# Second norm taken half by half in an attention and mixture-of-experts layer: DVE order, half chunks of the up products, a Newton step in two stages

## The chip, the cores and the metric

The kernel runs on 8 cores of one Trainium2 chip. Each core takes 512 tokens of its own (4 tiles of 128 tokens, 256 channels); two cores share a sequence of 1024 tokens, and each of them reads all of it for the keys and values. The cores don't talk to each other. The metric is the device time of the slowest core, in microseconds. The engines are named PE (TensorE), PEld (its weight load), DVE (VectorE), ACT (ScalarE), POOL (GpSimd) and SP (the DMA queue).

## The reference

```python
def _layernorm(x, axis=-1, eps=1e-05): ...          # no gain, no bias

def _L0_attn_ref(x, ...):                           # 16 heads of 16 channels
    q = softmax(x @ Wq.T + bq, over a head's 16 channels)
    k = softmax(x @ Wk.T + bk, over the tokens)
    state = einsum('bhnd,bhne->bhde', k, v); out = einsum('bhnd,bhde->bhne', q, state)
    out = (out - mu) * rsqrt(var + EPS) * ln_g + ln_b
    return out @ Wo.T + bo

def _L0_ffn_ref(h, ...):
    # router: sigmoid scores, best 2 of 4 groups, best 4 experts, normalised, times 2.5
    routed = sum over 16 experts of combine[:, e] * (relu(x2 @ wu.T) ** 2 @ wd.T)
    shared = relu(x2 @ shared_up.T) ** 2 @ shared_down.T     # 512 inner channels
    return routed + shared

x = x + _L0_attn_ref(_layernorm(x), ...)
x = x + _L0_ffn_ref(_layernorm(x), ...)
```

## The kernel before, in words

Every engine has its program written out by hand, in order; semaphores join them. Nothing is placed by a scheduler. A product of two fp32 matrices is made of three passes on split operands (high by high, low by high, high by low); names ending in `_hi` and `_lo` are those parts. ACT makes a high part, DVE or POOL the low part (raw minus high).

**Attention, up to `fold` and `project`.** `state_out(c)` on DVE (lines 874 and 876) finishes the state of one channel half; PE then transposes it (`state_turn`), multiplies it with the queries (`attend`, into two PSUM banks for token tiles 0, 1 and 2, 3), and folds it into the output weights. `project(c, t)` makes the output product of channel half c for token tile t, three matmuls each.

**The norms.** All go through `ln_var` (aggregate, add EPS), `ln_root` on ACT (logarithm, exponential: a rough 1/sqrt) and `ln_norm` on DVE: a Newton step in three small instructions (lines 801, 802, 804), each waiting for the one ahead of it, and for the shifted norms a fourth (809). The groups are x0, x1, x2 (first norm), o0, o1 (attention output), f0, f1 (second norm); index 0 is token tiles 0 and 1, index 1 is tiles 2 and 3. `residual(j)` (907) adds the product of a half to x, `f_stats`, `f_apply` (813 on DVE, 649 on ACT), `f_turn(j)` (PE, 448), `f_high(j)` (ACT, 654) and `f_low(j)` (DVE, 927) bring a half of the normed tokens to channel-major high and low parts.

**The feed-forward part.** It has 20 chunks of 128 inner channels: 4 of the shared expert, 16 of the experts. `up(j)` is the up product of a chunk for all 512 tokens (6 matmuls of 512 columns, line 496), `up_by_half(h, chunks)` the same for 256 tokens (6 matmuls of 256 columns), used for the first EARLY = 3 chunks. `down(j)` is 6 matmuls into banks 5 and 6 (538). `gate(j)` makes the router's logits of a half (461). `gate_exponent` (ACT, 691) starts the routing on DVE: lines 933 to 980, a chain of small instructions, the last of which (980) gives the weights. Then PE turns them (`g_turn`, 479) and spreads two experts' rows over the partitions (`g_rows`, 487); ACT copies them out (`g_out`, 696, `g_rows_copy`, 700). The rows of the other 14 experts go through DRAM: SP stores them and loads them back broadcast (265, 271). `down(0)` waits for both row copies, since its banks are those of the spreading. On ACT `relu(j)`, `square(j)` (660, 670, 674) make y of a shared chunk; for an expert's chunk DVE does it (`weigh`, 997 and 1001) and ACT copies (674); `y_low` (1008) is DVE's. From chunk 8 on PE alternates `up(s)` and `down(s - 4)`.

**Splitting the weights.** SP loads two chunks at a time into four slots (`f_load`, 254); ACT makes the high part (`f_split_hi`, 643), POOL the low part (`f_split_lo`, 1101). A load from the fifth on waits until POOL has split the two chunks that lie in its slot: `f_load(7)` waits for chunks 6 and 7. On SP the eight loads stand ahead of the store and the broadcast loads of the experts' rows:

```python
            for load in range(8):
                f_load(load)
            sp.wait_ge(gT_out, 1)
            sp.dma_start(g_dram, g_chan).then_inc(g_saved, 16)
            for n in range(2):
                g_load(n)
            f_load(8)
            f_load(9)
```

## Time and profile before

| what | value |
|---|---|
| median of 3 runs | 114.75 us (114.59 to 115.89) |
| the profiled execution's own time | 114.92 us |
| span of its slowest core (core 2) | 113.1 us, the other cores 111.5 to 113.0 |
| busy: PE, DVE, ACT, POOL | 91%, 69%, 45%, 32% of the span |
| granted PE clock by core, 0 to 7 | 1.000, 0.995, 0.985, 0.985, 0.985, 1.000, 1.000, 0.985 |

Times are from the start of the span of core 2. A clock of 1.0 is 2.4 GHz, 0.5 is 1.2 GHz. In a timeline row the first number is the start, the second the time from the first start to the last end of the instructions in the row; what stands in brackets is the idle time ahead of it and what ended it.

### The profile page before, as it was taken

The page shows a single profiled execution, that of the slowest core. Times are in us where ns is not written, and L with a number is a line of the kernel's source. Part 1 is how long each engine was busy: PE and PEld are TensorE (multiplying, and loading weights), DVE is VectorE, ACT ScalarE, POOL GpSimd, SP SyncE. Part 2 cuts the span into 40 slices and gives each one's busy share as a digit, 9 for nine tenths or more (in the row PEclk, how much of TensorE's full clock was granted, in tenths as well). Part 3 has the DMA queues.
Part 4 walks back from the last instruction along what each step waited for, and adds up shares of the span by engine and source line. Part 5 has one row for each costly group of instructions (what it writes and reads, how often), then busy time and mean ns, then how long its engine had stood idle before and what let it go on. Part 6 is the DMA issues. An engine that isn't in the chain of part 4 may idle for free.

```text
span 113.0 us, 1714 instructions; the slowest of 8 cores (111.5 to 113.1 us)
## 1 busy us (share of the span) xinstructions
PE 102.9 (91%) x590; PEld 88.8 (79%) x590; DVE 78.2 (69%) x203; ACT 50.9 (45%) x107; POOL 36.4 (32%) x35
## 2 busy tenths in 40 slices
PE   6947999999998797999969999999999999999970
PEld 6944789879997796889948888888888888888850
DVE  0299997897945799742886390999777777777340
ACT  4046327679765231526787943347433322222100
POOL 0004540469799900000000467075754400000000
PEclk9999589999999999999999999999999999999999
DMA  2899997000602574000000089999346000000004
GB/s 76 178 254 289 324 293 265 13 0 6 183 0 29 174 210 145 4 0 0 6 0 0 12 129 170 275 238 345 151 128 244 0 0 0 0 6 0 0 0 186
DMA packets 4072, 12.24 MB, mean 108 GB/s; under 512 B 592, under 2 KB 848, under 8 KB 3680
## 3 DMA queue, kind: packets, MB, share of 16 engines
q1 hardware_dynamic: 3920, 12.06, 38.1%
q8 instruction: 5, 0.08, 0.3%
q10 hardware_dynamic: 144, 0.07, 0.2%
q14 instruction: 3, 0.02, 0.1%
HBM read 11.57 MB, written 0.56 MB: 107 GB/s over the span
## 4 chain that ended last, share of the span: by engine, by line
PE 73%; DVE 17%; DMA 4%; ACT 2%; issue 2%
PE bank L538 24%; PE bank L496 20%; PE bank L305 7%; PE bank L377 7%; DMA x_tok<-x 4%; PE bank L334 3%; PE bank L461 2%; PE bank L487 2%; DVE x_tok L907 2%; PE bank L295 1%; DVE stats L898 1%; DVE stats L820 1%; PE bank L424 1%; DVE x_tok L1088 1%; PE bank L369 1%
## 5 line engine op out<-in xcount | busy, mean ns | idle before, releaser
L1101 POOL TENSOR_TENSOR w_lo<-raw_f,w_hi 128x512 fp32r<-128x512 f32 x20 | 25.7, 1293 | 39.9 <-ACT w_hi L643 39.8
L674 ACT ACTIVATE xT_hi<-bank 128x512 fp32r<-128x512 f32 x20 | 12.0, 601 | 25.4 <-DVE bank L1001 23.7
L1008 DVE TENSOR_TENSOR xT_lo<-bank,xT_hi 128x512 fp32r<-128x512 f32 x20 | 13.6, 683 | 2.7 <-ACT xT_hi L674 2.6
L496 PE MATMUL bank<-f_hi,w_hi 128*128 128x512 f32 (+1 forms) x46 | 13.3, 370 | 0.0
L496 PE MATMUL bank<-f_hi,w_lo 128*128 128x512 f32 (+1 forms) x46 | 12.9, 362 | 0.0
L496 PE MATMUL bank<-f_lo,w_hi 128*128 128x512 f32 (+1 forms) x46 | 12.9, 362 | 0.0
L538 PE MATMUL bank<-xT_hi,w_hi 128*128 128x512 f32 x40 | 12.6, 392 | 0.0
L538 PE MATMUL bank<-xT_hi,w_lo 128*128 128x512 f32 x40 | 12.5, 390 | 0.0
L538 PE MATMUL bank<-xT_lo,w_hi 128*128 128x512 f32 x40 | 12.5, 389 | 0.0
L643 ACT ACTIVATE w_hi<-raw_f 128x512 fp32r<-128x512 f32 x20 | 12.2, 626 | 0.0
L1001 DVE SCALAR_TENSOR_TENSOR bank<-bank,e_chan 128x512 f32<-128x512 f32 x16 | 11.2, 699 | 0.5
L288 PE MATMUL bank<-ones_c 128*128 128x128 f32 x66 | 9.6, 312 | 1.1 <-DVE eps_c L1012 1.1
L288 PEld LDWEIGHTS bank<-ones_c 128*128 128x128 f32 x66 | 9.3, 227 | 1.1 <-DVE eps_c L1012 1.1
L997 DVE SCALAR_TENSOR_TENSOR e_chan<-bank,xn 128x512 f32<-128x512 f32 x8 | 5.5, 688 | 5.7 <-DMA xn<-g_dram 2.9
L496 PEld LDWEIGHTS bank<-f_lo,w_hi 128*128 128x128 f32 x46 | 8.2, 188 | 1.4
L496 PEld LDWEIGHTS bank<-f_hi,w_lo 128*128 128x128 f32 x46 | 8.2, 188 | 1.4
L496 PEld LDWEIGHTS bank<-f_hi,w_hi 128*128 128x128 f32 x46 | 8.0, 189 | 1.1
L538 PEld LDWEIGHTS bank<-xT_hi,w_hi 128*128 128x128 f32 x40 | 7.4, 188 | 1.7 <-ACT xn L700 0.3
L538 PEld LDWEIGHTS bank<-xT_hi,w_lo 128*128 128x128 f32 x40 | 7.5, 188 | 1.6
L538 PEld LDWEIGHTS bank<-xT_lo,w_hi 128*128 128x128 f32 x40 | 7.5, 188 | 1.6
L377 PE MATMUL bank<-e_tok,xn 128*128 128x128 f32 x64 | 7.7, 277 | 0.2 <-ACT e_tok L632 0.2
L997 DVE SCALAR_TENSOR_TENSOR e_chan<-bank,e_tok 128x512 f32<-128x512 f32 x8 | 5.5, 689 | 3.4 <-PE bank L496 3.4
(143 smaller groups left out, 169.4 us busy)
## 6 DMA issues: line engine op xcount, KB each, us to landing
raw_f<-weights SPq DMA_DIRECT2D x10, 512.0 KB, 9.7
e_tok<-g_dram SPq DMA_DIRECT2D x2, 1024.0 KB, 8.5
x_tok<-x SPq DMA_DIRECT2D x4, 256.0 KB, 5.3
xn<-g_dram SPq DMA_DIRECT2D x1, 1024.0 KB, 9.1
xn<-g_dram SPq DMA_DIRECT2D x1, 512.0 KB, 7.2
out<-x_tok SPq DMA_DIRECT2D x2, 256.0 KB, 2.3
row_c<-rows SPq DMA_DIRECT2D x1, 392.0 KB, 8.7
raw_k<-weights SPq DMA_DIRECT2D x1, 256.0 KB, 5.8
```

Source lines behind the costliest of these rows:

```text
L288: pe.matmul(bank[:, at, 0:P], ones_c[:], ones_c[:], start=True, stop=True)
L305: mm = pe.matmul(bank[:, K_BANK[h][c], :], w[:, at:at + P], a[:, k, h * TOK:(h + 1) * TOK], start=first, stop=last)
L334: mm = pe.matmul(dst, a[:, k, t * P:(t + 1) * P], w[:, w_at + k * C:w_at + (k + 1) * C], start=first and n == 0, stop=n == 3 * KC - 1, ski ...
L377: mm = pe.matmul(bank[:, XE_BANK[c][k], c * P:(c + 1) * P], xn[:, t, k * P:(k + 1) * P], e_tok[:, t, c * P:(c + 1) * P], start=t == 0, sto ...
L496: mm = pe.matmul(bank[:, HID_BANKS[j % len(HID_BANKS)], tokens], w[:, at:at + P], a[:, k, tokens], start=n == 0, stop=n == 3 * KC - 1)
L538: mm = pe.matmul(bank[:, DOWN_BANKS[c], :], w[:, col:col + P], part[:, j % HB, :], start=j == 0 and n == 0, stop=j == CH - 1 and n == 2)
L643: a.activation(w_hi[:, f_columns(j)], f_raw(j), ACT.Copy).then_inc(f_w_hi, 1)
L674: a.activation(y_hi[:, j % HB, :], y, ACT.Copy).then_inc(y_hi_done, 1)
L997: v.scalar_tensor_tensor(out=u[:, j % HB, :], in0=hid, scalar=0.0, in1=g_of(e), op0=ALU.max, op1=ALU.mult).then_inc(weighed, 1)
L1001: v.scalar_tensor_tensor(out=bank[:, Y_BANKS[j % YR], :], in0=hid, scalar=0.0, in1=u[:, j % HB, :], op0=ALU.max, op1=ALU.mult).then_inc(ro ...
L1008: v.tensor_tensor(y_lo[:, j % HB, :], bank[:, Y_BANKS[j % YR], :], y_hi[:, j % HB, :].bitcast(F32), ALU.subtract).then_inc(y_lo_done, 1)
L1101: g.tensor_tensor(w_lo[:, f_columns(j)], f_raw(j), w_hi[:, f_columns(j)].bitcast(F32), ALU.subtract).then_inc(f_w_lo, 1)
```

## The change

The second norm (o0, o1, f0, f1) is reordered: DVE takes the variance of half 0 through to `f_apply(0)` with the steps for half 1 in between, and PE projects tiles 0 and 1 for both channel halves ahead of tiles 2 and 3. The residual's transposes (`x1_turn`) move from ahead of `f_turn(0)` to behind `f_turn(1)`. EARLY is 4: four chunks are taken by half, the first of each half ahead of `gate` of that half. The low part of f is waited for only ahead of the third pass. The gate's logits go to bank 1 and the idle matmuls to bank 7. The Newton step is one instruction for each token tile (r1*r1*(-(var+EPS)/2), with three operands of one column) and one for the group, in place of three dependent ones. On POOL three splits move ahead of the addition of the constant row (line 1135 before, 1140 after), and that addition waits for the state. AHEAD is 5, so the splits of chunks 6 and 7 move on ACT from the attention part into the feed-forward loop.

```diff
-LN_GROUPS = {..., "o0": (8, 10), "o1": (10, 12), "f0": (12, 14), "f1": (14, 16)}
+LN_GROUPS = {..., "o0": (8, 10), "f0": (12, 14), "o1": (10, 12), "f1": (14, 16)}
-EARLY = 3
-AHEAD = 6
+EARLY = 4
+AHEAD = 5
-GATE_BANK = 7
+GATE_BANK, WARM_BANK = 1, 7
@@ tensor @@
-            def up_product(j, tokens):
+            def up_product(j, tokens, lo_ready=0):
                 for w, a in ((w_hi, f_hi), (w_lo, f_hi), (w_hi, f_lo)):
+                    if a is f_lo and lo_ready:
+                        pe.wait_ge(fT_lo, lo_ready)
...
-            for c in range(KC):
-                for t in range(OWN):
-                    project(c, t)
-            warm(9, GATE_BANK)
+            for h in range(2):
+                for c in range(KC):
+                    for t in (2 * h, 2 * h + 1):
+                        project(c, t)
+            warm(12, WARM_BANK)
+            f_turn(0)
+            warm(2, WARM_BANK)
+            up_by_half(0, range(1))
+            gate(0)
+            up_by_half(0, range(1, EARLY))
+            f_turn(1)
             for c in range(KC):
                 x1_turn(c)
-            f_turn(0)
-            warm(6, GATE_BANK)
-            gate(0)
-            up_by_half(0, range(1))
-            f_turn(1)
-            up_by_half(0, range(1, EARLY))
+            up_by_half(1, range(1))
             gate(1)
-            up_by_half(1, range(EARLY))
+            up_by_half(1, range(1, EARLY))
...
             g_rows(1)
-            up(EARLY + 3)
             down(0)
@@ scalar @@
-            f_split_hi(6)                       # ahead of the copies of the turned queries
...
-            f_split_hi(7)                       # ahead of fold_high(0)
...
             ln_root("o0")
+            ln_root("f0")
             ln_root("o1")
-            ln_root("f0")
...
                     relu(ahead)
+                if j == 2:
+                    f_split_hi(6)
                 square(j)
@@ vector @@
-                done(v.tensor_scalar(root[:, 3, lo:hi], mv[:, lo:hi, 1], EPS, None, ALU.add))
+                done(v.tensor_scalar(root[:, 3, lo:hi], mv[:, lo:hi, 1], EPS, -0.5, ALU.add, ALU.mult))
...
-                then(v.tensor_tensor(r[:, 2], r[:, 1], r[:, 1], ALU.mult))
-                then(v.scalar_tensor_tensor(out=r[:, 2], in0=r[:, 2], scalar=-0.5, in1=r[:, 3], op0=ALU.mult,
-                                            op1=ALU.mult))
+                for n in range(hi - lo):
+                    one = slice(n, n + 1)
+                    last = v.tensor_scalar(r[:, 2, one], r[:, 1, one], r[:, 1, one], r[:, 3, one], ALU.mult, ALU.mult)
+                then(last)
...
             ln_var("o0")
-            o_stats(1)
             fold_low(1)
             ln_norm("o0")
-            ln_var("o1")
             residual(0)
             f_stats(0)
             ln_var("f0")
+            o_stats(1)
+            ln_var("o1")
+            ln_norm("f0")
+            f_apply(0)
             ln_norm("o1")
             residual(1)
-            ln_norm("f0")
-            f_apply(0)
+            f_low(0)
             f_stats(1)
             ln_var("f1")
-            f_low(0)
@@ gpsimd @@
+            for j in range(3, EARLY + 2):
+                f_split_lo(j)
             pool.wait_ge(row_done, 1)
+            pool.wait_ge(state_done, KC)
             g.tensor_tensor(x_const, x_tok[:, 0:OWN, :], ..., ALU.add).then_inc(const_done, 1)
-            for j in range(3, CH):
-                if j == 7:
-                    pool.wait_ge(state_done, KC)
+            for j in range(EARLY + 2, CH):
                 f_split_lo(j)
```

**Place 1, ACT, from `square(1)` to the copy of the second spread row.** L643 (before) and L642 (after) are `f_split_hi`, L660 and L659 are `relu`, L670, L674 and L669, L673 are `square`, L700 and L699 the spread rows' copies. Before:

```order
61 L674 ACTIVATE xT_hi<-bank 128x512 [waits squared]
62 L660 ACTIVATE e_chan<-bank 128x512 [waits hid_full] x2
63 L670 ACTIVATE bank<-e_chan 128x512 [waits y_lo_done,relu_done]
64 L674 ACTIVATE xT_hi<-bank 128x512 [waits squared]
65 L696 ACTIVATE raw_k<-bank 16x512 [waits gT_full]
66 L700 ACTIVATE xn<-bank 128x512 [waits g_rows_full]
67 L643 ACTIVATE w_hi<-raw_f 128x512 [waits f_in0]
68 L670 ACTIVATE bank<-e_chan 128x512 [waits y_lo_done,relu_done]
69 L674 ACTIVATE xT_hi<-bank 128x512 [waits squared]
70 L700 ACTIVATE xn<-bank 128x512 [waits g_rows_full]
```

After:

```order
59 L673 ACTIVATE xT_hi<-bank 128x512 [waits squared]
60 L659 ACTIVATE e_chan<-bank 128x512 [waits hid_full] x2
61 L642 ACTIVATE w_hi<-raw_f 128x512 [waits f_in3]
62 L669 ACTIVATE bank<-e_chan 128x512 [waits y_lo_done,relu_done]
63 L673 ACTIVATE xT_hi<-bank 128x512 [waits squared]
64 L695 ACTIVATE raw_k<-bank 16x512 [waits gT_full]
65 L699 ACTIVATE xn<-bank 128x512 [waits g_rows_full]
66 L642 ACTIVATE w_hi<-raw_f 128x512 [waits f_in3]
67 L669 ACTIVATE bank<-e_chan 128x512 [waits y_lo_done,relu_done]
68 L673 ACTIVATE xT_hi<-bank 128x512 [waits squared]
69 L699 ACTIVATE xn<-bank 128x512 [waits g_rows_full]
```

Row 61 is new there: the split of chunk 6 stands behind the two relus and ahead of the square that waits for DVE's `y_lo_done`. Row 66 was the split of chunk 8 (f_in0) and is now that of chunk 7 (f_in3).

**Place 2, PE, from the second half's transposes to the second half's gate.** L448 is `f_turn(1)`, L471 `x1_turn`, L461 `gate(1)`, L496 (before) and L498 (after) the up products by half. Before:

```order
110 L448 MATMUL bank<-ident_c,q_tok 128x128 [waits fn_dve]
111 L448 MATMUL bank<-ident_c,q_tok 128x128 [waits fn_act]
112 L448 MATMUL bank<-ident_c,q_tok 128x128 x2
113 L496 MATMUL bank<-f_hi,w_hi 128x256 [waits f_w_hi,f_w_lo,fT_lo,fT_hi]
114 L496 MATMUL bank<-f_hi,w_hi 128x256
115 L496 MATMUL bank<-f_hi,w_lo 128x256 x2
116 L496 MATMUL bank<-f_lo,w_hi 128x256 x2
117 L496 MATMUL bank<-f_hi,w_hi 128x256 [waits f_w_lo,f_w_hi]
118 L496 MATMUL bank<-f_hi,w_hi 128x256
119 L496 MATMUL bank<-f_hi,w_lo 128x256 x2
120 L496 MATMUL bank<-f_lo,w_hi 128x256 x2
121 L461 MATMUL bank<-gate_parts,f_hi 128x32 [waits fT_lo,gate_lo,gate_hi]
```

After:

```order
124 L448 MATMUL bank<-ident_c,q_tok 128x128 x2
125 L471 MATMUL bank<-ident_c,x_tok 128x128 [waits x1_done]
126 L471 MATMUL bank<-ident_c,x_tok 128x128 x3
127 L471 MATMUL bank<-ident_c,x_tok 128x128 [waits x1_done]
128 L471 MATMUL bank<-ident_c,x_tok 128x128 x3
129 L498 MATMUL bank<-f_hi,w_hi 128x256 [waits f_w_lo,f_w_hi,fT_hi]
130 L498 MATMUL bank<-f_hi,w_hi 128x256
131 L498 MATMUL bank<-f_hi,w_lo 128x256 x2
132 L498 MATMUL bank<-f_lo,w_hi 128x256 [waits fT_lo]
133 L498 MATMUL bank<-f_lo,w_hi 128x256
134 L461 MATMUL bank<-gate_parts,f_hi 128x32 [waits fT_lo,gate_lo,gate_hi]
```

Between the transposes and the gate there stood two half chunks of the first half. Now all four of them stand ahead of the transposes, and behind them are eight transposes of the residual and one half chunk of the second half, whose last two matmuls wait for `fT_lo`.

**Place 3, POOL, from the splits of chunks 1 and 2 on.** L1101 (before) and L1103 (after) are splits, L1135 and L1140 the addition of the constant row. Before:

```order
16 L1101 TENSOR_TENSOR w_lo<-raw_f,w_hi 128x512 [waits f_w_hi] x2
17 L1133 TENSOR_TENSOR q_tok<-q_tok,q_sum 128x512 [waits q_sum_done]
18 L1133 TENSOR_TENSOR q_tok<-q_tok,q_sum 128x512
19 L1135 TENSOR_TENSOR x_tok<-x_tok,o_row 128x1024 [waits row_done]
20 L1101 TENSOR_TENSOR w_lo<-raw_f,w_hi 128x512 [waits f_w_hi] x4
21 L1101 TENSOR_TENSOR w_lo<-raw_f,w_hi 128x512 [waits f_w_hi,state_done]
```

After:

```order
16 L1103 TENSOR_TENSOR w_lo<-raw_f,w_hi 128x512 [waits f_w_hi] x2
17 L1135 TENSOR_TENSOR q_tok<-q_tok,q_sum 128x512 [waits q_sum_done]
18 L1135 TENSOR_TENSOR q_tok<-q_tok,q_sum 128x512
19 L1103 TENSOR_TENSOR w_lo<-raw_f,w_hi 128x512 [waits f_w_hi] x3
20 L1140 TENSOR_TENSOR x_tok<-x_tok,o_row 128x1024 [waits state_done,row_done]
21 L1103 TENSOR_TENSOR w_lo<-raw_f,w_hi 128x512 [waits f_w_hi] x14
```

The splits of chunks 3, 4 and 5 moved ahead of the addition, and the wait for the state moved from the split of chunk 7 to the addition. SP's order is unchanged.

## Rows read from the trace of the kernel before

**Rows 1.** Cores: span and mean granted clock, of two of the eight.

```profile
core 0: 111.9 us, clock 1.000
...
core 2: 113.1 us, clock 0.985
```

**Rows 2.** Chain that ended last, from the second gate on: start us, us, what.

```profile
52.51 1.05 PE bank L461 x8
...
53.58 0.29 ACT r_exp L691
...
59.23 0.24 DVE r_root L980
```

**Rows 3.** Timeline 60 to 65 us: from the first y_low to down(0).

```profile
60.16 0.60 ACT L670 ACTIVATE bank<-e_chan 128x512 f32<-128x512 f32 x1 [1.18 <-DVE xT_lo L1008]
...
64.50 0.30 PEld L538 LDWEIGHTS bank<-xT_hi,w_hi 128*128 128x128 f32 x2 [0.26 <-ACT xn L700]
```

**Rows 4.** Timeline near 9 us: end of the norm of group x1.

```profile
9.05 0.16 DVE L804 SCALAR_TENSOR_TENSOR root<-root 128x2 f32<-128x2 f32 x1
9.25 0.16 DVE L809 SCALAR_TENSOR_TENSOR root<-mv,root 128x2 f32<-128x2 f32 x1
9.32 0.73 DVE L813 TENSOR_SCALAR xn<-x_tok,mv,root 128x256 f32<-128x256 f32 x2
```

**Rows 5.** Timeline: DVE instructions with two SBUF inputs beside POOL's.

```profile
14.20 0.72 POOL L1119 TENSOR_SCALAR o_bias<-ones_c,col_c 128x128 f32<-128x128 f32 x2
...
14.62 0.31 DVE L804 SCALAR_TENSOR_TENSOR root<-root 128x4 f32<-128x4 f32 x1
...
31.25 2.36 POOL L1135 TENSOR_TENSOR x_tok<-x_tok,o_row 128x1024 f32<-128x1024 f32 x1
...
33.58 6.30 POOL L1101 TENSOR_TENSOR w_lo<-raw_f,w_hi 128x512 fp32r<-128x512 f32 x5
...
36.55 0.97 DVE L876 TENSOR_TENSOR state<-state,bv_heads 128x128 f32<-128x128 f32 x1
...
37.66 0.30 PE L410 MATMUL bank<-ident_c,state 128*128 128x128 f32 x1 [1.10 <-DVE state L876]
```

**Rows 6.** Timeline: the second norm's halves, from residual(0) to f_turn(1).

```profile
41.95 0.88 DVE L907 SCALAR_TENSOR_TENSOR x_tok<-bank,root,x_tok 128x256 f32<-128x256 f32 x2
...
47.89 0.69 DVE L927 TENSOR_TENSOR f_lo<-bank,f_hi 128x512 fp32r<-128x512 f32 x1 [0.43 <-ACT f_hi L654]
...
50.40 0.60 PE L448 MATMUL bank<-ident_c,q_tok 128*128 128x128 f32 x4
```

**Rows 7.** Timeline 54 to 59 us: relu(0), and relu(2) with relu(3), on ACT.

```profile
54.39 0.60 ACT L660 ACTIVATE e_chan<-bank 128x512 f32<-128x512 f32 x1 [0.53 <-PE bank L496]
...
57.90 1.08 ACT L660 ACTIVATE e_chan<-bank 128x512 f32<-128x512 f32 x2
```

**Rows 8.** Line 794 (variance and EPS), all seven: duration ns min, median, max.

```profile
L794 DVE TENSOR_SCALAR root<-mv x7: 169/170/323, 6.3 to 47.3; 128x2 f32<-128x2 f32 x6, 128x4 f32<-128x4 f32 x1
```

**Rows 9.** Timeline: the experts' rows from store to use, and a split.

```profile
61.88 0.33 SPq L271 DMA_DIRECT2D g_dram<-raw_k  x1
...
62.24 0.61 ACT L643 ACTIVATE w_hi<-raw_f 128x512 fp32r<-128x512 f32 x1
...
62.93 1.29 POOL L1101 TENSOR_TENSOR w_lo<-raw_f,w_hi 128x512 fp32r<-128x512 f32 x1 [23.05 <-ACT w_hi L643]
...
63.47 0.34 SPq L265 DMA_DIRECT2D xn<-g_dram  x1
...
69.47 0.69 DVE L997 SCALAR_TENSOR_TENSOR e_chan<-bank,xn 128x512 f32<-128x512 f32 x1 [1.54 <-DMA xn<-g_dram]
...
75.50 0.62 PE L538 MATMUL bank<-xT_hi,w_hi 128*128 128x512 f32 x2
```

**Rows 10.** PE's first transposes on core 2, then on core 0 (timeline of each).

```profile
8.90 0.54 PE L295 MATMUL bank<-ident_c,xn 128*128 128x128 f32 x2 [2.05 <-DVE xn L813]
...
8.42 0.55 PE L295 MATMUL bank<-ident_c,xn 128*128 128x128 f32 x2 [0.58 <-DVE xn L813]
```

More of the change, by code:

```diff
@@ L503, in up_by_half @@
                 pe.wait_ge(fT_hi, h + 1)
-                pe.wait_ge(fT_lo, h + 1)
                 for j in chunks:
@@ L507, in up_by_half @@
                     pe.wait_ge(*f_lo_done(j))
-                    mm = up_product(j, slice(h * 2 * P, (h + 1) * 2 * P))
+                    mm = up_product(j, slice(h * 2 * P, (h + 1) * 2 * P), h + 1)
                     if h == HALVES - 1:
@@ L775, in _ @@
             v = nc.vector
-            steps = [0]
+            steps, halved = [0], {}
             def done(instruction):
@@ L793, in ln_var @@
                 dve.wait_ge(var_ready, LN_ORDER[name] + 1)
-                done(v.tensor_scalar(root[:, 3, lo:hi], mv[:, lo:hi, 1], EPS, None, ALU.add))
+                done(v.tensor_scalar(root[:, 3, lo:hi], mv[:, lo:hi, 1], EPS, -0.5, ALU.add, ALU.mult))
+                halved[name] = steps[0]
             def ln_norm(name):
```

5 lines of the change are left out of this document (2 added, 3 removed).

## The prediction

> **What bounds the kernel now.** I read the cores first, then the chain that ended last, then the timeline around each place where the chain leaves PE. The slowest core is core 2, 113.1 us at a mean clock of 0.985, against 111.9 on core 0 at 1.000 [rows 1]; the difference is the start, to which I come back among the rivals. On the chain [rows 2] the time has three parts. Up to the second gate (`gate(1)`, which starts at 52.51) PE and the norms alternate. From the gate's end no PE work counts: the exponential at 53.58, the router's chain on DVE up to line 980 (59.23 to 59.47), PE's turning at 59.52. And from `down(0)` on PE runs dense to the end, up and down products with no wait: nothing that is done there earlier or later on another engine changes the end, as long as PE finds its data.
>
> The middle part is the one to look at closely. The chain prints PE from 59.52 on as if PE were the limit, but the timeline [rows 3] says that `down(0)` waited for ACT's copy of the second spread row, 0.26 us. ACT had been idle until `y_low` ended (1.18 us, until 60.16) and then ran square(2), the logits' copy, row copy, split, square(3), row copy with no gap. So `down(0)` at 64.50 is tied to the end of `gate(1)` by ACT and DVE, 64.50 - 52.51 = 11.99 us from the gate's start, and not by PE's own work, which fits in between with a wait at 59.5 already. PE products moved ahead of it gain nothing while this stands; only an earlier `gate(1)` does, or a shorter router.
>
> **The change, part by part.** The sum is made on core 2 of the profiled execution (span 113.1, own time 114.92, so 1.8 around the span; the median of the runs is 0.17 lower).
>
> *Newton step.* Dependent DVE instructions of this size start 0.20 us apart, independent ones 0.07 apart (804 to 809, 809 to 813) [rows 4]. Three dependent ones become two independent and one: 0.07 + 0.20 in place of 2 x 0.20 ahead of the last, so 0.13 less for each group of two tiles. Two such groups (x0, x1) lie on the path at the start: -0.25. The x2 group has PE work over it and gives nothing.
>
> *POOL.* Line 876 took 0.97 us for 128 columns and ended when a POOL split did; PE waited 1.10 us for it [rows 5]. The same happens in small at 14.62: an instruction of 0.16 us on two tiles' columns [rows 4] took 0.31, to the end of POOL's second instruction of the 0.72 us pair [rows 5]. So a DVE instruction with two SBUF inputs stands still until the POOL instruction that started ahead of it has ended. After the change POOL's three splits start where the addition does now, at 31.25, and take 6.30 / 5 = 1.26 us each, to 35.0, and the addition waits for 876 itself. 876 should then take about 0.27 (0.16, and 127 more columns at about 1 ns): -0.70 for everything behind it. The addition then ends about 2.4 us later, near 39.3, ahead of its reader `residual(0)`, which I put at 40.4; it costs nothing unless it slips by 1.1 us.
>
> *First half of the second norm.* `residual(0)` was ready only behind o_stats(1), the o1 variance and 18 projection matmuls; now it has neither ahead and needs 12 matmuls. Shifting the rows by -0.70 and taking out o_stats(1) (0.77) gives a start near 40.4 against 41.95 [rows 6]. Then f_stats and the variance (1.5), o_stats(1) with its variance (1.2, DVE would have been free for ln_norm some 0.8 us earlier), three dependent norm steps (0.5): `f_apply(0)` on ACT starts near 44.2, and after 2.6 us for it, the transposes, f_high and f_low, `f_low(0)` ends near 46.8 against 48.58 [rows 6]. That is 1.8 us earlier, a real gain at this point.
>
> *What eats it.* From there to `gate(1)` PE had: gate(0) 0.88, one half chunk 0.79, the transposes. Now [place 2] it has two matmuls of chunk 0 (0.24), gate(0) 0.88, three half chunks (0.79 + 2 x 0.72) ahead of `f_turn(1)`. With 0.14 from DVE to PE: 46.8 + 0.14 + 0.24 + 0.88 + 2.23 = 50.3, against 50.40 [rows 6]. The data for `f_turn(1)` is ready at 49.8, so PE is late there, not the norm. Behind it the path f_high, f_low, PE is as long as before, and the eight transposes (0.95) fit beside it, but two matmuls of chunk 0 (0.24) now stand between `fT_lo` and `gate(1)`. So `gate(1)` starts near 52.5 + 0.1 without the gain at the start, and near 52.4 with it: -0.1. I take 0.0, with -0.3 to +0.3 for the pieces.
>
> *The router meets a split.* Before, POOL was idle through the whole router, 23.05 us up to 62.93 [rows 9]. Now ACT splits chunk 6 right behind relu(3) [place 1]. From relu(0) to relu(3)'s end takes 57.90 + 1.08 - 54.39 = 4.59 us [rows 7]; relu(0) waited for PE before, and no longer does, since chunk 0 stands ahead of `gate(1)`. It starts at the exponential's end, 53.87, or a little ahead (the rows overlap by 0.1). Relus end at 58.46, the split takes 0.61 and POOL starts 0.08 after its end (62.85 to 62.93) [rows 9]: 59.15 at the latest. 58.95 if ACT's instructions overlap: two relus take 1.08 in place of 2 x 0.60 [rows 7], so 0.1 is saved behind relu(3), and 0.1 behind the exponential. Line 980 starts at 59.23 [rows 2] and has two SBUF inputs. So POOL is first, by 0.08 to 0.28 us, and holds it for its 1.29 us [rows 9]: 980 ends at 60.4 to 60.6 in place of 59.47. The cost is +0.9 to +1.1, all of it on the tie to `down(0)`; where POOL comes second it is 0.0. Nothing covers it: PE waits for the turning, ACT for `y_low`. I take +1.0, for the margin has the same sign at both ends.
>
> The variance's `tensor_scalar`, with one SBUF input, took 0.17 us in all places but one, where a POOL split ran beside it and it took 0.32 [rows 8]. In the change the one of o0 stands beside the long addition, so up to 0.15 is inside the 0.3 above. The Trainium skill (SBUF — State Buffer, section Who interferes with whom) counts a tensor_scalar in a 2-port mode among those that stand until the other's end; by that it would be held up to 0.4 us there, and the sum would be 0.3 higher.
>
> *PE products.* One more chunk (1.37 us) is done ahead of the turning. It fills a wait of PE's and makes another: after the turning PE has one chunk and the second spread row, ready near 63.9, and waits about 1.5 us for ACT's copy at 65.5. Gain 0.0. The other edits (banks, number of idle matmuls, ln order on ACT) cost nothing: PE idles there.
>
> *SP.* `f_load(7)` waits for the split of chunk 7, which was done at 40 us and now follows the first row copy on ACT: its split stands where chunk 8's stood (62.24, now +1.0), so POOL ends at 62.93 + 1.29 + 1.0 = 65.2. SP is in order, so the store of the experts' rows goes from 61.88 to 65.5 and the first broadcast load from 63.47 to 67.1 [rows 9], 3.6 us later. DVE's weigh of chunk 6 waited until 69.47 for it and will start near 73.1 to 74; behind it on DVE is `y_low(5)`, which ends 2.0 us after its start, near 76. It is read by the third pass of `down(5)`, 75.50 + 0.9 + the 1.0 of above = 77.4 [rows 9]. So it is hidden by about 1.4 us. Later chunks gain 0.8 us of slack each, since DVE needs 1.9 us and PE 2.7 us a chunk.
>
> Sum: 0.0 + 1.0 = +1.0 on the span, 114.1, own time 115.9; less 0.17 for the median: **115.7 us**.
>
> **The rivals.**
>
> *The split misses the router.* POOL starts behind 980, or 980 isn't held. For: the margin is 0.06 at the narrow end. Against: both times hang on the same exponential, so they don't drift apart. It gives 114.7, no change.
>
> *The start keeps its clock.* On core 2 PE waited 2.05 us for the first transposes and then ran at 1.2 GHz from 11 to 14.5 us; core 0 waited 0.58 and kept 2.4 GHz [rows 1, 10]. From the first transpose to the end core 2 takes 104.2 us, core 0 (first transpose at 8.42) 103.5: the price is 0.7. The Newton step shortens the wait by 0.13 only, and by the clocks four cores were slowed so (0.985); all four must be spared. It gives 115.0, and 113.9 to 114.0 together with the case above. The same cause could speak against the change later on: PE's two new waits (1.9 us ahead of the turning, 1.5 ahead of `down(0)`) are like core 2's. If the clock falls there and `down` runs at 1.2 GHz for as long as on core 2, half of 3.5 us is lost, 1.75: 117.4.
>
> By the Trainium skill (TensorE: Matmul & The Clock Gate, section HAM oscillation) a long idle gap of PE brings the low clock back, and it speaks against both new waits; this trace agrees at the start of the slow cores only.
>
> *The experts' rows come late (slower).* The place is `down(5)`, by way of weigh(6) and `y_low(5)` on DVE. The first broadcast load took 69.47 - 63.47 = 6.0 us to its use [rows 9]. Now `f_load(7)`'s 512 KB, as many as its own, are ahead of it. If each takes the half of the 6.0 that is not start and landing, that is +0 to +3 us; if the load takes 3.5 us longer, weigh(6) starts at 76.6, `y_low(5)` ends at 78.6 and its reader, then ready at 77.4, is 1.2 us late; with the same again at the next load 2.1: 117.8. It decides once the load takes about 2 us more than before.
>
> *The order doesn't take effect.* The rows of places 1 to 3 exclude that: each engine's order is as written.
>
> **How the numbers follow.** Forecast (router held, gate unmoved) 0.50 at 115.7; the split misses 0.20 at 114.7; the start's clock, alone or with it, 0.14 at 113.9 to 115.0; rows late 0.09 at 117.8, clock lost later 0.07 at 117.4. The range leaves out the lower end of the third, below 113.7, and the upper parts of the last two, above 117.3. A change of 2% (2.3 us: below 112.45 or above 117.05) is about what a measurement of this kernel can tell from none: faster 0.04, same 0.82, slower 0.14.
>
> **What would show it.** Line 980's successor should show about 1.2 us in place of 0.24, ending with POOL's split of chunk 6; 876's successor about 0.27; `gate(1)` within 0.3 of 52.5; the wait ahead of `down(0)` named after ACT's row copy, 1 us or more; weigh of chunk 6 waiting 3 us or more for its load, with no wait of PE behind it. The forecast is wrong if 980 is not stretched, if PE waits after 66 us, or if a core's clock falls after 15 us.

## The result, and the profile after

| | before | after |
|---|---|---|
| median of the runs | 114.67 us (113.63 to 115.89, 4 runs) | 116.84 us (116.33 to 121.98, 4 runs) |
| ratio | | 1.022, 95% interval 1.0161 to 1.0279 |
| the profiled execution's own time, span | 114.92, 113.1 us | 116.33, 114.5 us |

Slower by 2.2%; the interval, 1.6 to 2.8%, leaves no doubt that it is slower, but it reaches to both sides of 2%. The run of 121.98 was one with a disturbed die and is not in the ratio, but it is in the median: that of the other three is 116.39. The cores of the changed kernel differ by 2.9 us, by 1.6 before, and this time not by the clock:

```profile
core 0: 112.1 us, clock 1.000
core 1: 114.5 us, clock 1.000
...
core 3: 111.6 us, clock 0.998
...
core 5: 114.2 us, clock 1.000
...
core 7: 114.4 us, clock 1.000
```

I cut each core's span at three marks, the first transpose (295), `gate(1)` and `down(0)`, as differences of starts in its timeline:

| us | before, core 0 | before, core 2 | after, core 0 | after, core 5 | after, core 1 |
|---|---|---|---|---|---|
| start to first transpose | 8.42 | 8.90 | 7.98 | 8.44 | 7.92 |
| to `gate(1)` | 43.09 | 43.61 | 43.04 | 43.03 | 43.52 |
| to `down(0)` | 12.02 | 12.00 | 12.73 | 12.74 | 12.74 |
| to the end | 48.37 | 48.59 | 48.35 | 49.99 | 50.32 |

At full clock the second line hasn't moved. Core 1's extra 0.5 is from its input, as DVE waited 1.03 us for the last tokens there; cores 2 and 6, at 43.6, have 0.5 more too, of which core 2 shows a wait of 0.52 for POOL's split of the query weights. The third line is 0.72 longer on all eight cores. The fourth is 1.5 to 1.9 longer on cores 1, 5 and 7 than it was on the same cores before, and 48.3 to 49.0 on the others. The first is, I take it, shorter by chance: its mean over eight cores was 8.38 before and 7.89 after, but 8.0 to 8.7 in the twelve kernels below, which start like one of these two or a mix of them.

The chain of the slowest core (core 1), its pieces from `residual(0)` on (start us, us, what), answers to [rows 2]:

```profile
39.11 0.88 DVE x_tok L909 x2
...
43.42 0.87 PE bank L448 x4
...
47.00 2.25 PE bank L498 x18
49.68 0.87 PE bank L471 x8
50.56 1.04 PE bank L498 x6
51.60 0.81 PE bank L461 x8
...
58.09 1.05 DVE r_root L982
62.60 1.27 POOL w_lo L1103
64.32 4.06 DMA g_dram<-raw_k
68.39 7.33 DMA xn<-g_dram
75.84 0.70 DVE e_chan L999
77.18 0.69 DVE xT_lo L1010
77.91 0.74 PE bank L536 x2
```

Three things are new on it: 18 matmuls of half chunks, eight transposes and six more matmuls ahead of the gate, line 982 (980 before) at 1.05 us, and from 62.6 to 77.9 no PE, but POOL's split of chunk 7, the store and the load of the experts' rows, `weigh(6)` and `y_low(5)`. The timeline of the same core shows the state and the second norm [rows 5, 6]:

```profile
35.03 0.29 DVE L878 TENSOR_TENSOR state<-state,bv_heads 128x128 f32<-128x128 f32 x1
...
35.47 2.37 POOL L1140 TENSOR_TENSOR x_tok<-x_tok,o_row 128x1024 f32<-128x1024 f32 x1 [1.94 <-DVE state L878]
35.47 0.30 PE L410 MATMUL bank<-ident_c,state 128*128 128x128 f32 x1 [0.43 <-DVE state L878]
...
37.39 0.47 DVE L793 TENSOR_SCALAR root<-mv 128x2 f32<-128x2 f32 x1
...
38.11 0.44 DVE L804 TENSOR_SCALAR root<-root 128x1 f32<-128x1 f32 x2
...
38.58 0.16 DVE L806 SCALAR_TENSOR_TENSOR root<-root 128x2 f32<-128x2 f32 x1
...
44.95 0.69 DVE L929 TENSOR_TENSOR f_lo<-bank,f_hi 128x512 fp32r<-128x512 f32 x1
...
49.09 0.60 PE L448 MATMUL bank<-ident_c,q_tok 128*128 128x128 f32 x4
```

PE waits 0.43 us for the state in place of 1.10, line 793 is stretched beside the addition ([rows 8] had 0.32 at most), and the first norm step (804, two one-column instructions) has the next one 0.47 us behind its start. The router and `down(0)`, same core [rows 3, 9]:

```profile
56.12 1.08 ACT L659 ACTIVATE e_chan<-bank 128x512 f32<-128x512 f32 x2
...
57.07 0.64 ACT L642 ACTIVATE w_hi<-raw_f 128x512 fp32r<-128x512 f32 x1
...
57.79 1.26 POOL L1103 TENSOR_TENSOR w_lo<-raw_f,w_hi 128x512 fp32r<-128x512 f32 x1 [19.96 <-ACT w_hi L642]
...
58.09 1.05 DVE L982 SCALAR_TENSOR_TENSOR r_root<-r_root,r_sum 128x64 f32<-128x64 f32 x1
...
59.19 0.60 PE L479 MATMUL bank<-ident_c,r_root 128*16 128x128 f32 x4 [1.80 <-DVE r_root L982]
...
63.94 0.33 SPq L254 DMA_DIRECT2D raw_f<-weights  x1
...
64.18 0.73 PE L536 MATMUL bank<-xT_hi,w_hi 128*128 128x512 f32 x2 [1.20 <-ACT xn L699]
...
64.32 0.42 SPq L271 DMA_DIRECT2D g_dram<-raw_k  x1
...
68.39 0.34 SPq L265 DMA_DIRECT2D xn<-g_dram  x1
...
75.84 0.69 DVE L999 SCALAR_TENSOR_TENSOR e_chan<-bank,xn 128x512 f32<-128x512 f32 x1 [8.24 <-DMA xn<-g_dram]
...
77.91 0.74 PE L536 MATMUL bank<-xT_lo,w_hi 128*128 128x512 f32 x2 [1.64 <-DVE xT_lo L1010]
```

POOL's split starts at 57.79, line 982 at 58.09, and both end within 0.1 us of each other. This is what "held" means below: the DVE instruction stands until the POOL instruction that began ahead of it has ended. The store stands behind `f_load(7)` (63.94) and has landed when the load starts, 4.07 us later; before that took 63.47 - 61.88 = 1.59 [rows 9]. In the same view of core 0, the load that started at 67.59 was used at 72.65, and PE didn't wait:

```profile
67.59 0.34 SPq L265 DMA_DIRECT2D xn<-g_dram  x1
...
72.65 0.69 DVE L999 SCALAR_TENSOR_TENSOR e_chan<-bank,xn 128x512 f32<-128x512 f32 x1 [5.47 <-DMA xn<-g_dram]
```

### The profile page after: what moved, and what is told of

It reads as the page before. It is cut to its first block, busy times and chain, and to the rows that moved or that the text cites. A ratio compares the mean times of both kernels' runs of the same rounds, so it can differ in the third digit from the quotient of the medians.

```text
span 114.5 us, 1724 instructions; the slowest of 8 cores (111.6 to 114.5 us)
## 1 busy us (share of the span) xinstructions
PE 103.3 (90%) x594; PEld 88.7 (77%) x594; DVE 78.3 (68%) x205; ACT 50.8 (44%) x107; POOL 36.7 (32%) x35
## 4 chain that ended last, share of the span: by engine, by line
PE 56%; DMA 18%; DVE 12%; ACT 3%; SPq 3%; issue 2%; POOL 2%; DVEq 0%; POOLq 0%; ACTq 0%
PE bank L536 17%; PE bank L498 16%; DMA row_c<-rows 8%; PE bank L377 6%; DMA xn<-g_dram 6%; DMA g_dram<-raw_k 4%; PE bank L334 3%; PE bank L305 2%; PE bank L424 2%; PE bank L436 2%; PE bank L461 1%; DVE x_tok L1090 1%; PE bank L369 1%; PE bank L448 1%; DVE xT_lo L1010 1%
## 5 line engine op out<-in xcount | busy, mean ns | idle before, releaser
L1103 POOL TENSOR_TENSOR w_lo<-raw_f,w_hi 128x512 fp32r<-128x512 f32 x20 | 25.7, 1289 | 43.9 <-ACT w_hi L642 43.9
L673 ACT ACTIVATE xT_hi<-bank 128x512 fp32r<-128x512 f32 x20 | 12.0, 600 | 26.8 <-DVE bank L1003 25.1
L498 PE MATMUL bank<-f_hi,w_hi 128*128 128x512 f32 (+1 forms) x48 | 13.6, 364 | 0.2 <-ACT f_hi L653 0.2
L498 PE MATMUL bank<-f_lo,w_hi 128*128 128x512 f32 (+1 forms) x48 | 13.3, 358 | 0.0
L498 PE MATMUL bank<-f_hi,w_lo 128*128 128x512 f32 (+1 forms) x48 | 13.1, 354 | 0.0
L642 ACT ACTIVATE w_hi<-raw_f 128x512 fp32r<-128x512 f32 x20 | 12.3, 627 | 0.0
L288 PE MATMUL bank<-ones_c 128*128 128x128 f32 x64 | 10.5, 337 | 1.1 <-DVE eps_c L1014 1.1
L288 PEld LDWEIGHTS bank<-ones_c 128*128 128x128 f32 x64 | 10.1, 251 | 1.1 <-DVE eps_c L1014 1.1
L498 PEld LDWEIGHTS bank<-f_lo,w_hi 128*128 128x128 f32 x48 | 8.5, 188 | 1.7 <-DVE f_lo L929 0.4
L498 PEld LDWEIGHTS bank<-f_hi,w_hi 128*128 128x128 f32 x48 | 8.3, 189 | 1.6 <-ACT f_hi L653 0.4
L498 PEld LDWEIGHTS bank<-f_hi,w_lo 128*128 128x128 f32 x48 | 8.5, 189 | 1.3
L377 PEld LDWEIGHTS bank<-e_tok,xn 128*128 128x128 f32 x64 | 7.4, 192 | 0.5 <-ACT e_tok L631 0.5
```

What stands on the lines that cost most here:

```text
L288: pe.matmul(bank[:, at, 0:P], ones_c[:], ones_c[:], start=True, stop=True)
L377: mm = pe.matmul(bank[:, XE_BANK[c][k], c * P:(c + 1) * P], xn[:, t, k * P:(k + 1) * P], e_tok[:, t, c * P:(c + 1) * P], start=t == 0, sto ...
L498: mm = pe.matmul(bank[:, HID_BANKS[j % len(HID_BANKS)], tokens], w[:, at:at + P], a[:, k, tokens], start=n == 0, stop=n == 3 * KC - 1)
L642: a.activation(w_hi[:, f_columns(j)], f_raw(j), ACT.Copy).then_inc(f_w_hi, 1)
L673: a.activation(y_hi[:, j % HB, :], y, ACT.Copy).then_inc(y_hi_done, 1)
L1103: g.tensor_tensor(w_lo[:, f_columns(j)], f_raw(j), w_hi[:, f_columns(j)].bitcast(F32), ALU.subtract).then_inc(f_w_lo, 1)
```

## The experiments

All ratios are to the kernel before on the same chip. Where PE's marks are given they are from cores at full clock.

**The two costs behind the gate.** The split that meets line 982 and the order on SP can be taken away one at a time. First both at once, by splitting chunks 6 and 7 on ACT as early as before:

```diff
+            f_split_hi(6)          # behind f_split_hi(5)
+            f_split_hi(7)          # behind the copy of the turned state
-                if j == 2:
-                    f_split_hi(6)
-AHEAD = 5
+AHEAD = 6
```

> The changed kernel with the splits of chunks 6 and 7 put back on ACT into the attention part (AHEAD 6 again); everything else of the change stays. Theory A (the slowdown is two costs: the router's last step held by POOL's split of chunk 6, 0.74 us, and the experts' rows late because SP's eighth load waits for the split of chunk 7, 1.2 to 1.6 us of PE wait on the slowest cores; the reordered norm itself gives nothing): both go, the last router step back to 0.24 us, no PE wait after down(0), the way from gate(1) to the turning 7.0 us; time as before, 114.4 to 114.9, ratio 0.995 to 1.005. Theory B (the reordered norm and the half chunks are what costs): it stays at 116 to 117.

Measured: 115.24 us, ratio 1.0044 [0.9994, 1.0094]. `gate(1)` to turning 6.94 (7.75 in the change, 7.01 before), to `down(0)` 11.92, no wait of PE behind it on any core. So the place of the two splits carries both costs. POOL's split of chunk 6 now met the o0 norm (line 806 took 0.51 on core 3), but `residual(0)` waits for PE there. Then the one on SP alone:

```diff
-            for load in range(8):
+            for load in range(7):
                 f_load(load)
...
                 g_load(n)
+            f_load(7)
```

> The changed kernel with SP's eighth weight load moved behind the two broadcast loads of the experts' rows; ACT and POOL unchanged. Theory A: the store goes out when ACT has copied the logits (near 61.5 us), the first broadcast load lands as before, DVE's weigh of chunk 6 waits 1.5 to 3 us, PE has no wait after down(0); the last router step stays at 1.05 us. Time 115.2 to 115.6, 0.5 to 0.8 us above before. Theory B: no gain, 116.5 to 117.

Measured: four runs from 116.96 to 120.92, too far apart for a ratio, and even the lowest is above the 115.2 to 115.6 that I expected. In the profile the waits are as expected: the router is held as in the change (7.75, 12.73), no core waits behind `down(0)`, and the store takes 1.6 us on all eight. Core 2 there:

```profile
61.28 0.34 SPq L271 DMA_DIRECT2D g_dram<-raw_k  x1
62.88 0.34 SPq L265 DMA_DIRECT2D xn<-g_dram  x1
...
67.57 0.69 DVE L1000 SCALAR_TENSOR_TENSOR e_chan<-bank,xn 128x512 f32<-128x512 f32 x1 [0.25 <-DMA xn<-g_dram]
```

And POOL's splits alone, held back until the router is done:

```diff
+            pool.wait_ge(weight_done, 1)
             for j in range(EARLY + 2, CH):
                 f_split_lo(j)
```

> The changed kernel with POOL waiting for the router's last step ahead of its split of chunk 6; SP unchanged. Theory A: the last router step is 0.24 us again and gate(1) to turning 7.0 us, down(0) 0.7 us earlier; the rows are still late by as much against PE, with a PE wait of 0 to 1.6 us at down(5) on some cores. Time 0.6 to 0.8 us under the changed kernel: 116.0 to 116.3. A rival, that the held step only shifts the wait (PE waits for the split of chunk 6 instead): the step is short, but down(0) doesn't move and the time stays at 116.8.

Measured: four runs from 116.31 to 121.59, too far apart for a ratio. The profile: turning at 6.93, `down(0)` at 11.91 behind the gate, and PE still waits 0.96, 0.62 and 1.11 us behind `down(0)` on cores 0, 5 and 6. Line 982 has its 0.23 us again, and POOL, which now starts 0.3 us behind it, no longer holds it. Core 1:

```profile
57.57 0.23 DVE L982 SCALAR_TENSOR_TENSOR r_root<-r_root,r_sum 128x64 f32<-128x64 f32 x1
...
57.88 1.27 POOL L1103 TENSOR_TENSOR w_lo<-raw_f,w_hi 128x512 fp32r<-128x512 f32 x1 [20.56 <-DVE r_root L982]
```

Both edits together:

> The changed kernel with both: SP's eighth load behind the broadcast loads, and POOL's wait for the router. Theory A: both costs gone, 114.4 to 114.9, the sum of the two single effects. If a third cost exists (the clock lowered in PE's waits, the reordered norm), it stays above 115.2.

Measured: 115.03 (0.1 above the expected range), ratio 1.0056 [1.0012, 1.01]; 6.93, 11.91, no late rows. By the marks the two costs are separate, and the two mends add. What is left is a change whose `gate(1)` at full clock stands where it stood (43.05), although DVE's first half is 1.9 us early. On cores whose PE runs a stretch of the start at 1.2 GHz (mean clock 0.985) it doesn't stand there: 44.2 to 44.4 us behind the first transpose on cores 2, 3 and 7, where the four such cores of before had 43.6 to 43.9. That is some 0.6 us, about what 1.0056 is; such a core was the slowest in most executions of both kernels.

**Where the first half's 1.9 us went.** e4 with the half chunks placed otherwise:

```diff
-            up_by_half(0, range(1, EARLY))
+            up_by_half(0, range(1, EARLY - 1))
             f_turn(1)
+            up_by_half(0, range(EARLY - 1, EARLY))
...
-            up_by_half(1, range(1))
             gate(1)
-            up_by_half(1, range(1, EARLY))
+            up_by_half(1, range(EARLY))
```

> The changed kernel with both repairs (SP's eighth load behind the broadcast loads, POOL waits for the router), and on PE one half chunk of the first half moved behind f_turn(1), and the second half's first half chunk moved behind gate(1). Theory A (down(0) hangs on gate(1), and the PE products stood ahead of gate(1)): f_turn(1) 0.4 us sooner, gate(1) 0.6 to 0.7 us sooner (42.4 after the first transpose at full clock), down(0) as much sooner; 0.6 us under the kernel with both repairs, 113.9 to 114.3 and 0 to 0.5 under before. Rival: gate(1) is held by the norm's own chain and not by PE, no gain.

Measured: 114.61, ratio 0.9991 [0.9953, 1.0028], no gain that shows, and above the 113.9 to 114.3 expected; but `gate(1)` is at 42.39, 0.65 earlier as expected. Why so little of it reaches the time stays open. The marks, in us behind the first transpose (starts; state and f_low: ends), from the timelines of cores at full clock:

| | state (876, 878) | residual(0) | f_low(0) | f_turn(1) | gate(1) |
|---|---|---|---|---|---|
| before | 28.07 | 32.51 | 39.14 | 40.98 | 43.08 |
| after | 26.92 | 30.72 | 37.24 | 40.68 | 43.03 |
| e8 | 26.93 | 30.73 | 37.25 | 40.03 | 42.39 |
| e6, Newton step alone | 27.57 | 32.04 | 38.88 | 40.71 | 42.81 |
| e5, POOL alone | 27.41 | 33.03 | 39.66 | 41.50 | 43.60 |
| e10, POOL alone, late | 27.39 | 31.96 | 38.60 | 40.43 | 42.53 |
| e12 | 26.82 | 30.63 | 37.05 | 39.77 | 42.07 |

**POOL's order alone**, on the kernel before:

```diff
+            for j in range(3, 6):
+                f_split_lo(j)
             pool.wait_ge(row_done, 1)
+            pool.wait_ge(state_done, KC)
...
-            for j in range(3, CH):
-                if j == 7:
-                    pool.wait_ge(state_done, KC)
+            for j in range(6, CH):
```

> The kernel before with one part of the change alone: on POOL the splits of chunks 3, 4 and 5 ahead of the addition of the constant row, and that addition waits for the state. Theory A: the second state addition on DVE (line 876 of before) takes 0.29 us in place of 0.97, PE's wait for it goes from 1.10 to 0.43, and gate(1) comes 0.65 to 0.70 us sooner after the first transpose (42.4 in place of 43.08 on a core at full clock); nothing behind takes it back, so 0.6 to 0.7 us less: 113.7 where before is 114.4. Rival: residual(0) then waits for the addition and the gain is 0 to 0.3.

Measured: 115.72, ratio 1.0102 [1.0069, 1.0136], 1% slower. The expectation failed. The state comes 0.66 earlier, `residual(0)` 0.52 later. Between them, core 5:

```profile
38.09 2.52 POOL L1101 TENSOR_TENSOR w_lo<-raw_f,w_hi 128x512 fp32r<-128x512 f32 x2
...
39.42 1.21 DVE L802 SCALAR_TENSOR_TENSOR root<-root 128x2 f32<-128x2 f32 x1
```

The splits of chunks 6 and 7 moved behind the later addition and onto the o0 norm: the hold had changed its victim. To show that this is the whole loss, one line more:

```diff
+            pool.wait_ge(fn_act, 2)
             for j in range(6, CH):
```

> The kernel before with the changed kernel's POOL order (splits of chunks 3 to 5 ahead of the addition of the constant row, the addition behind the state) and one more wait: POOL starts the splits of chunks 6 to 8 only when ACT has applied the second half of the second norm (fn_act 2, near 48.5 us). In the version without that wait, line 802 of group o0 was held 1.21 us by the split of chunk 7 and the second gate came 0.52 us later than before although the state came 0.67 earlier. Theory (a DVE instruction with two SBUF inputs stands until the POOL instruction that started ahead of it has ended, and that hold is the whole loss): no line of ln_norm of o0 over 0.35 us, the second gate 42.4 us behind the first transpose in place of 43.08 (-0.67), down(0) 12.0 behind the gate, so 0.6 to 0.7 us faster than before, ratio 0.994. Rival (the addition, which now runs 2.4 us further back beside o_stats and the variance, costs by itself, or the later splits hold something of f1 or of the router): the second gate 42.8 to 43.6 us behind the first transpose, ratio 0.998 to 1.005, and a DVE row over twice its usual length beside a POOL row.

Measured: 113.94, ratio 0.995 [0.9919, 0.9982], half a percent faster than before. Line 802 took 0.16, `gate(1)` 42.4 to 42.6 on the six cores at full clock, `down(0)` 12.0 behind it. The gain is 0.5 and not 0.67. Line 794, beside the addition, took 0.47 here in place of 0.32, and the way from the state to `residual(0)` is 0.13 longer (the table's first two columns), which fits; no run takes it away alone. In the changed kernel the late splits of chunks 6 and 7 spared the norm this hold and put it on the router instead.

**The Newton step alone**, on the kernel before (the two hunks of `ln_var` and `ln_norm` of the change):

> The kernel before with the Newton step of the change alone. The prediction had it 0.13 us faster for each group of two tiles. In the changed kernel's trace the two one-column tensor_scalars take 0.44 to 0.46 us together, and the step's next instruction starts 0.49 us after the first, where before it was 0.40 (0.20 for each of two). By that it is 0.09 us slower for a group: first transposes 0.1 later and gate(1) 0.2 to 0.4 us later than 43.08 after the first transpose; time 0.2 to 0.4 us above before, 114.6 to 114.8. By the prediction's figure it would be 0.2 to 0.5 us under it.

Measured: 115.26, ratio 0.9988 [0.9942, 1.0034], no difference that shows, where I had expected it slower. There are two effects of opposite sign. For two tiles the next instruction starts 0.49 us behind the first of the pair, where before it started 0.38 behind the first of two dependent ones (7.21 to 7.59, core 0 before). For x2, beside POOL's split of the query weights, it is the other way round. Core 1 of this run, then of the kernel before:

```profile
11.80 1.29 POOL L1099 TENSOR_TENSOR w_lo<-raw_q,w_hi 128x512 fp32r<-128x512 f32 x1 [1.55 <-ACT w_hi L714]
11.94 0.81 DVE L805 TENSOR_SCALAR root<-root 128x1 f32<-128x1 f32 x4
12.78 0.32 DVE L807 SCALAR_TENSOR_TENSOR root<-root 128x4 f32<-128x4 f32 x1
```

```profile
12.12 1.28 POOL L1096 TENSOR_TENSOR w_lo<-raw_q,w_hi 128x512 fp32r<-128x512 f32 x1 [1.55 <-ACT w_hi L714]
...
12.26 1.16 DVE L801 TENSOR_TENSOR root<-root 128x4 f32<-128x4 f32 x1
13.46 0.30 DVE L802 SCALAR_TENSOR_TENSOR root<-root 128x4 f32<-128x4 f32 x1
```

The four `tensor_scalar` whose operands are columns aren't held, the `tensor_tensor` in their place is. The state comes 0.50 earlier; the later norms give back half of it (`gate(1)` -0.27).

That holds at full clock alone. The transposes of x2, first on core 1 of before (full clock), then on core 1 of this run (full clock), then on core 2 of before (0.985), where they start 8.09 us behind the first transpose in place of 7.08:

```profile
15.15 1.52 PE L295 MATMUL bank<-ident_c,xn 128*128 128x128 f32 x8
```

```profile
14.73 1.04 PE L295 MATMUL bank<-ident_c,xn 128*128 128x128 f32 x8
```

```profile
16.99 1.04 PE L295 MATMUL bank<-ident_c,xn 128*128 128x128 f32 x8
```

At full clock PE got ahead of DVE there and lost 0.5 us within the eight matmuls; on the slowed core it came later and lost nothing, so there is nothing to win. The state of this run's five cores at 0.984 or 0.985 comes 28.6 to 28.9 us behind the first transpose, as on the four of before, and `gate(1)` 43.8 to 44.2, where it was 43.6 to 43.9.

**Toward a better kernel.** e7 is e8 with the split of chunk 7 behind the copy of the second spread row:

```diff
                     g_rows_copy(1)
-                if 2 <= j < CH - AHEAD:
+                    f_split_hi(7)
+                if 3 <= j < CH - AHEAD:
                     f_split_hi(j + AHEAD)
```

> As the one with the PE order, and on ACT the split of chunk 7 moved behind the second spread row's copy. Theory A: down(0) hangs on ACT's queue between y_low and that copy, and the split is 0.5 us of it: down(0) 11.4 in place of 11.9 us after gate(1), and 0.5 us less again, 113.4 to 113.8. Rival: the split of chunk 7 is then late for PE's up product of it (needed 2.9 us after down(0) starts), and the gain turns into a wait there.

Measured: 114.47 (expected: 113.4 to 113.8), ratio 0.9928 [0.9875, 0.9981]; `down(0)` 11.71 behind the gate, 0.28 less where I had put 0.5: ACT's copy now starts as PE's second spread row ends (61.15 and 61.19 on core 1), so PE was the last to come. e11 is the change with the early splits of e1, PE's order of e8, and POOL held by `fn_act`, 2:

> The changed kernel with the early splits of chunks 6 and 7 on ACT (AHEAD = 6), the fourth half chunk of the first half behind f_turn(1) and all of the second half's chunks behind gate(1), and POOL's splits of chunks 6 and on held until ACT has applied the second half of the second norm (fn_act 2), in place of until the router's weights. So POOL is free in the second norm and in the router, ACT has no split between relu(3) and the row copies, and SP's load 7 waits for splits that end near 51 us. Theory: second gate 42.4 us behind the first transpose, down(0) 11.7 behind the gate (one split less ahead of the second row copy than with the split at square(2)), no wait of PE behind down(0): 0.9 to 1.0 us faster than before, ratio 0.991. Rival (the splits of chunks 6 and 7 now run at 48.5 to 51 and hold a DVE instruction there, or down(0) is tied by something else than ACT's split): second gate 42.7 or later, or down(0) 12.0 behind the gate, ratio 0.995 to 1.0.

Measured: 115.48, ratio 0.9987 [0.9938, 1.0035], as the rival had it. `gate(1)` 42.39 as expected, `down(0)` 11.99 and not 11.7: the split of chunk 8 had moved up into the place that chunk 7's had left. Four of its eight cores were at 0.985 from the start. e12 takes the old three instructions for groups of two tiles, the new ones for x2:

> As the version before this one (e11), with the three dependent instructions of the old Newton step for the groups of two tiles (x0, x1, o0, f0, o1, f1), and the one-column instructions for the group of four tiles (x2) alone. By the rows so far the one-column pair starts the next instruction 0.49 us after its first, the two dependent ones 0.40, so each group of two should be 0.09 faster: two at the start ahead of the first transposes, and o0 and f0 ahead of the second gate. Theory: first transpose 0.1 to 0.2 us earlier, second gate 0.1 to 0.2 us closer to it (42.2 to 42.3), together -0.2 to -0.4 us against e11. Rival (PE sets the second gate there, not the norm): second gate unchanged within 0.05, only the start's 0.1 to 0.2.

Measured: 114.42, ratio 0.9949 [0.9912, 0.9985]; `gate(1)` 42.07, 0.32 closer, more than expected. The rival, that PE sets it, falls. Last, e12 with the split of chunk 8 behind the row copy:

> As e12, with ACT's split of chunk 8 behind the copy of the second spread row in place of ahead of it. Theory (the tie between the second gate and down(0) has one ACT split in it, and PE's second spread row, which ends 1.1 us ahead of down(0) in e7, is what is left): down(0) 11.7 behind the second gate in place of 11.99, so 0.3 us faster than e12, ratio to before 0.992. Rival (nothing of it reaches the end, since the split of chunk 8, now later, makes up(8) or POOL late): down(0) at 11.7 and a wait of PE behind it, ratio 0.995 or more.

Measured: 113.58, ratio 0.9886 [0.9849, 0.9923], 1.1% faster than before and the best here: `down(0)` 11.46 behind the gate (0.53 less, more than expected), no wait behind it.

## Why the prediction was right and where it was wrong

The time, 116.84, is within the range (113.7 to 117.3), 1.1 us above the forecast of 115.7, and what was forecast as no change (0.82) was slower by 2.2%, at the edge of what the forecast called a change. That the number lies so near owes something to luck. The forecast's four parts on core 2, set against those of the slowest core of the profiled execution (core 1, the table above): the start is 0.98 shorter, the way to `gate(1)` 0.09, the way to `down(0)` 0.26, and the end is 1.73 longer. The early start hid more than half of the error at the end. Of the steps, in their order:

*`down(0)` is tied to `gate(1)` by ACT and DVE.* Right: 11.9 to 12.0 in every kernel whose router isn't held and which has a split of ACT between the row copies, 11.5 to 11.7 in the two with none there (e7, e13).

*Newton step, -0.13 a group, x2 nothing.* Wrong for the groups of two tiles, and for x2 right only at the low clock. The pair costs 0.1 more, not 0.13 less: the pitch of 0.07 us came from an instruction of two columns and its follower [rows 4], and I carried it over to one-column ones with column scalars, which the trace of before didn't have. And x2 brought 0.5 at the state on cores at full clock, since the held instruction was on the path there. [rows 5] had shown its neighbour held at 14.62, and I named it without asking what it set. On core 2, on which the sum was made, PE does have its work over it, as I had said, and on the five such cores of e6 x2 gives nothing. At full clock the two errors have opposite signs: forecast was -0.25, and e6 has -0.27 at the gate and, by the rows, some 0.2 more ahead of the first transposes, so little of the gain is left. At 0.985 nothing makes up for the pairs.

*POOL, -0.70.* Right for the state (line 876, now 878: 0.97 to 0.29; PE's wait 1.10 to 0.43; e5 and e10 give 0.67). What e5 adds is that the place of the next splits decides whether it stays. The Trainium skill (SBUF — State Buffer, section Who interferes with whom) says that a DVE instruction with two SBUF inputs contends with a GpSimd instruction that reads SBUF, and one with at most one input outside the 2-port modes doesn't. The rows agree: 1.05, 1.21 and 1.16 us held, against 0.81 for four of the column form in the place of the last, and 0.45 for two of them in e1, beside a split (on core 1 at 38.49, POOL's from 38.17). In the same section the Trainium skill counts `tensor_scalar` among the operations that can be in a 2-port mode and so be blocked; line 793, 0.47 beside the addition and ending with it (37.86 and 37.84), agrees. That cost the sum nothing, since `residual(0)` waited 0.37 us for PE behind it.

*First half 1.8 us earlier, and eaten by the half chunks.* Right in mechanism: 1.9 at `f_low(0)`, 0.3 left at `f_turn(1)`, 0.05 at `gate(1)`; moving the half chunks gives 0.65 back (e8). The size was luck: the 1.9 has x2's 0.5 in it, which the forecast's 1.8 hadn't, so the rest was 0.4 too large. From the end of `f_low(0)` to `gate(1)` it is 5.8 us after and 3.9 before, at either clock. At 0.985, without x2's 0.5, the first half comes 1.3 us earlier (in e4 38.4 to 38.6, before 39.7 to 40.0) and `gate(1)` 0.6 us later, where I had taken 0.0 with -0.3 to +0.3.

*The router is held, +1.0.* Right in mechanism and in order (POOL 0.30 us ahead of 982, I had 0.08 to 0.28); 0.74 at the turning, 0.72 at `down(0)`. The term was taken 0.3 too large. About half of that is my own sum: POOL from 58.95 to 59.15 and 1.29 us long ends at 60.24 to 60.44, and line 980 would end with it, not at 60.4 to 60.6. Measured, the hold is 0.81 us (1.05 less the step's own 0.24), and without it the way from `gate(1)` to the turning is 0.08 shorter than before (6.93 in e3, 7.01), which together gives the 0.74. e3 takes the hold away alone.

*SP, cost 0, hidden by 1.4 us.* This is the step that failed. PE waited 1.64, 1.27 and 1.21 us for it on cores 1, 5 and 7 and 0.35 on core 2, and a wait of PE behind 66 us was one of my own signs that the forecast is wrong. The chain of reasons was the right one, to the instruction: `f_load(7)` behind the split, the store behind it, `weigh(6)`, `y_low(5)`, the third pass of `down(5)`. Two of its sizes were off. The store was taken with its old 1.6 us; behind a 512 KB load it took 3.3 to 4.1 on the eight cores (e2, where it goes first: 1.6). The load was taken at core 2's 6.0 us, one draw. The other cores' rows of before had the spread; core 7, at `clock` 0.985 like core 2:

```profile
63.14 0.34 SPq L265 DMA_DIRECT2D xn<-g_dram  x1
...
71.15 0.69 DVE L997 SCALAR_TENSOR_TENSOR e_chan<-bank,xn 128x512 f32<-128x512 f32 x1 [3.58 <-DMA xn<-g_dram]
```

That is 8.0 us, and core 5 had 4.8. Before, three of the eight cores had over 7. After, it was 4.8 to 7.5, no longer than before, so the load isn't slowed by `f_load(7)` in front of it, as the rival had it. The two times together decide. Added up they are 10.21 us on core 2 (PE's wait: 0.35), 11.08 on core 7 (1.21), 11.15 on core 5 (1.27) and 11.52 on core 1 (1.64): each time the wait is the sum less 9.87, and the four cores that didn't wait had 8.2 to 8.9. So, as an estimate from these rows, neither would have cost much alone: with the old store of 1.6 even the slowest load of before, 8.0, stays under 9.87, and the longest store with a load of 6.0 is 0.2 over it. The rival had the right place, and its 1.2 us for one late load was near; its carrier was the wrong one, its end (117.8) some 1 us too high, and 0.09 too small. By the Trainium skill (DMA: Bandwidth & Descriptors, section Queues, rings and completion order), each DMA engine consumes a queue's descriptors in ring order. The store's 4.07 against 1.6 agrees.

*The start's clock.* In the profiled execution all cores kept it, and the first transposes came 0.5 earlier in the mean, which the rows coming late ate. I don't count it as an effect: in their profiled executions kernels with this same start had 0 to 5 cores at 0.985. Its price rose: up to `gate(1)` such a core lost 0.5 to 0.8 us to one at full clock before, and 1.2 to 1.4 in e4.

*Clock lost later.* It didn't happen: behind waits of 1.8 us at 59 and 1.2 at 64 the mean clock was 0.998 or 1.000 on all cores.

What stays open: a ratio for each of the two costs alone, since the runs of e2 and e3 lay too far apart; by the profile the costs are 0.72 on every core, and 1.2 to 1.6 of waiting on three and 0.35 on a fourth. No run sets the clock of the start, so its price is read off the cores as they came.

## What to carry to other kernels

When a split of the work is moved, follow everything that its end releases, on every queue, and give each transfer behind it the time that it takes with its new neighbour in front. Where the end is set by the slowest of eight cores, a margin is read from the core on which that transfer is slowest, not from the slowest core of the kernel, and a gain is read on cores at both clocks. Moving POOL's work can hand the hold to another instruction, as in e5: look for the next instruction with two SBUF inputs that it will meet, or put POOL where DVE reads PSUM (in e10 line 927, which reads a bank, took its 0.69 us beside a split that began 0.49 ahead of it).
